# A graph network on one core: first-layer gathers without waits, degrees counted beside the first 336 scatters, and other indirect transfers kept two in flight

## The diff under test

The gathers of the first layer and of the attention pass are issued without waits and signal one semaphore per buffer. The degree counting moves out of the chunk loop and behind it, beside the first scatters, which become 336 in place of 224; it is written out chunk by chunk, and so no longer a loop. The first 336 scatters and the last 448 wait so that two are in flight; those between wait only when a chunk signals that it has landed. The side transfers of every dense pass (56 gathers, 56 scatters) are kept two in flight, where they used to be tied to TensorE's progress or free; the 56 side scatters of the first pass stay free. The third layer's gathers keep their pairs. The zero writes move from the ACT queue to the SP queue, `agg` is cleared on GpSimd, and the first layer's table is transposed one group ahead and written in five pieces.

```diff
-    HEAD, NEXT, PAUSE = 4 * GRP, 4 * GRP + 24, 20 * GRP
+    HEAD, NEXT, PAUSE = 6 * GRP, 6 * GRP + 24, (BT - 8) * GRP
+    PACED = [*range(HEAD // GRP), *range(PAUSE // GRP, BT)]
+    UNPACED = [c for c in range(BT) if c not in PACED]
...
-        def lane_of(lanes, t):
-            return lanes[t // BATCH % 2]
-
-        def lane_free(pool, lanes, t):
-
-            n = t // BATCH
-            if t % BATCH == 0 and n >= 2:
-                pool.wait_ge(lanes[n % 2], 16 * BATCH * (n // 2))
...
# dense_pass, the side gathers (the side scatters in the same way, but not in the first pass)
-                            if t and t % 4 == 0 and not scatters:
-                                pool.wait_ge(cells_used, LOAD0 + t // 2)
+                            landed = extra_in[t % 2]
+                            if t >= 2:
+                                pool.wait_ge(landed, at(landed, 16 * (t // 2)))
...
+        def chunk_landed(pool, c):
+
+            if c in PACED:
+                for k in range(2):
+                    pool.wait_ge(paced_out[k], 8 * GRP * (PACED.index(c) + 1))
+            else:
+                u = UNPACED.index(c)
+                pool.wait_ge(adj_out[u % 2], 16 * GRP * (u // 2 + 1))
+            pool.sem_inc(scattered, 1)
...
             for t in range(first, last):
-                lane_free(pool, adj_out, t)
-                if t % GRP == BATCH and t > GRP:
-                    pool.sem_inc(scattered, 1)
+                c = t // GRP
+                if c in PACED:
+                    n = PACED.index(c) * GRP + t % GRP
+                    done = paced_out[n % 2]
+                    if n >= 2:
+                        pool.wait_ge(done, 16 * (n // 2))
+                else:
+                    done = adj_out[UNPACED.index(c) % 2]
                 pool.indirect_dma_start(out=adj, ...)
+                if c and t % GRP == (2 if c in PACED and c - 1 in PACED else GRP - 1):
+                    chunk_landed(pool, c - 1)
...
# l0_pass; the attention pass likewise
-                                lane_free(pool, gathered, c * CH + t)
-                                row_gather(pool, rows[b][:, t, :], table_l0, idx[b][:, t:t + 1]).then_inc(lane_of(gathered, c * CH + t), 16)
+                                row_gather(pool, rows[b][:, t, :], table_l0, idx[b][:, t:t + 1]).then_inc(gathered[b], 16)
...
-                            one_hots(c)
                             if last:
                                 cells_of_edges(link)
...
                         scan(link, n_chunks - 1)
+                        for c in range(n_chunks):
+                            one_hots(c)
...
                                 one_chunk(2 * i + b, b, i)
-                                degrees(2 * i + b)
+                        for c in range(n_chunks):
+                            degrees(c)
```

More of the change, by code:

```diff
@@ L86, in gnn_kernel @@
     SLOTS = 4
-    BATCH = 2
-    assert C_MSG % (2 * BATCH) == 0
     TX = HL + T + HR
     assert TX % GRP == 0 and P * BT <= 32 * P and C_MSG == GRP
-    HEAD, NEXT, PAUSE = 4 * GRP, 4 * GRP + 24, 20 * GRP
+    HEAD, NEXT, PAUSE = 6 * GRP, 6 * GRP + 24, (BT - 8) * GRP
+    PACED = [*range(HEAD // GRP), *range(PAUSE // GRP, BT)]
+    UNPACED = [c for c in range(BT) if c not in PACED]
+    PAIR = 2
+    assert GRP % 2 == 0 and C_MSG % (2 * PAIR) == 0
     GROUPS = [(4 * g, min(4, NJ - 4 * g)) for g in range(-(-NJ // 4))]
@@ L180, in gnn_kernel @@
         s_write = signal("s_write")
+        agg_blank = signal("agg_blank")
         s_agg = signal("s_agg")
@@ L185, in gnn_kernel @@
         cells_turned = signal("cells_turned")
-        adj_out = [signal(f"adj_out{k}") for k in range(2)]
+        adj_out = [signal(f"adj_out{b}") for b in range(2)]
+        paced_out = [signal(f"paced_out{k}") for k in range(2)]
         scattered = signal("scattered")
@@ L205, in gnn_kernel @@
         sums_blank = signal("sums_blank")
-        extra_in = signal("extra_in")
-        over_out = signal("over_out")
+        extra_in = [signal(f"extra_in{k}") for k in range(2)]
+        over_out = [signal(f"over_out{k}") for k in range(2)]
         over_back = signal("over_back")
@@ L212, in gather_signals @@
         def gather_signals(tag):
-            return [signal(f"gathered_{tag}{k}") for k in range(2)]
-        def lane_of(lanes, t):
-            return lanes[t // BATCH % 2]
-        def lane_free(pool, lanes, t):
-            n = t // BATCH
-            if t % BATCH == 0 and n >= 2:
-                pool.wait_ge(lanes[n % 2], 16 * BATCH * (n // 2))
+            return [signal(f"gathered_{tag}{b}") for b in range(2)]
         def row_gather(pool, dest, table_ap, index):
@@ L271, in prepare @@
                 w_copied = signal("w_copied")
+                PIECES = 5
                 mid = slice(HL, HL + T)
@@ L289, in _ @@
                                                 base=0, pattern=[[-1, P]], channel_multiplier=1).then_inc(s_pool, 1)
+                        nc.gpsimd.memset(agg[:], 0.0).then_inc(agg_blank, 1)
                     @block.sync
@@ L305, in _ @@
                         sp.dma_start(src_rows, turn[:, mid]).then_inc(s_write, 16)
-                        sp.wait_ge(s_vdone, 2)
-                        sp.dma_start(table_l0.rearrange("(p j) f -> p j f", p=P), l0_rows[:]).then_inc(s_write, 16)
-                        sp.wait_ge(s_write, 32)
+                        for k in range(PIECES):
+                            g0, g1 = k * len(GROUPS) // PIECES, (k + 1) * len(GROUPS) // PIECES
+                            js = slice(GROUPS[g0][0], sum(GROUPS[g1 - 1]))
+                            sp.wait_ge(s_ev, at(s_ev, g1))
+                            sp.dma_start(table_l0.rearrange("(p j) f -> p j f", p=P)[:, js, :], l0_rows[:, js, :]).then_inc(s_write, 16)
+                        sp.wait_ge(s_write, 16 + 16 * PIECES)
                     @block.scalar
@@ L331, in _, with turn_rows @@
                         pe.wait_ge(x_in, 16)
-                        pe.wait_ge(w_copied, 48)
-                        linear_pe(pe, [x_cur], [wb], 112, pt, xt, po)
+                        def turn_rows(g):
+                            j0, nj = GROUPS[g]
+                            if g >= 2:
+                                pe.wait_ge(s_xt, at(s_xt, g - 1))
+                            nc.tensor.transpose(pt[g % 2][0:nj * D, 0:P], x_cur[:, j0:j0 + nj, :].rearrange("p j f -> p (j f)"),
+                                                ident[:]).then_inc(s_tp, 1)
+                        turn_rows(0)
+                        for g, (j0, nj) in enumerate(GROUPS):
+                            if g + 1 < len(GROUPS):
+                                turn_rows(g + 1)
+                            if g == 0:
+                                pe.wait_ge(w_copied, 48)
+                            pe.wait_ge(s_xt, at(s_xt, g + 1))
+                            if g >= 2:
+                                pe.wait_ge(s_ev, at(s_ev, g - 1))
+                            nc.tensor.matmul(po[g % 2][:, 0:nj * 112], xt[g % 2][0:nj * D, 0:P], wb[0:nj * D, 0:nj * 112],
+                                             start=True, stop=True).then_inc(s_mm, 1)
                     @block.vector
@@ L340, in _ @@
                         V.memset(wb[:], 0.0).then_inc(w_zero, 1)
+                        v.wait_ge(w_in, 14 * 16)
+                        link(V.tensor_scalar(wb[0:D, 8:64], wb[0:D, 8:64], R3, None, ALU.mult))
+                        V.tensor_scalar(wb[0:D, 64:88], wb[0:D, 64:88], R6, None, ALU.mult).then_inc(w_scaled, 1)
                         v.wait_ge(s_in, 144)
@@ L353, in _ @@
                         linear_out(v, l0_rows, 112, po)
-                        v.sem_inc(s_vdone, 1)
                         link(V.tensor_scalar(place_p[:], place_t[:], P - 1, None, ALU.bitwise_and))
@@ L412, in prepare @@
                 close(s_pool, 9)
-                close(s_vdone, 2)
-                close(s_write, 32)
+                close(s_vdone, 1)
+                close(s_write, 16 + 16 * PIECES)
                 linear_closed()
@@ L656, in _ @@
                         act.dma_start(over[:], over_rows.rearrange("(p t) f -> p t f", p=P)).then_inc(over_turned, 16)
-                        act.wait_ge(over_out, at(over_out, 16 * NS))
+                        for landed in over_out:
+                            act.wait_ge(landed, at(landed, 8 * NS))
                         act.dma_start(back[:], ov_rows.rearrange("(p j) f -> p j f", p=P)).then_inc(over_back, 16)
@@ L679, in _ @@
                         for t in range(NS):
-                            if t and t % 4 == 0 and not scatters:
-                                pool.wait_ge(cells_used, LOAD0 + (OV_R + 1) * SLICES + t // 2)
+                            landed = over_out[t % 2]
+                            if t >= 2 and not scatters:
+                                pool.wait_ge(landed, at(landed, 16 * (t // 2)))
```

(27 more changed lines are left out.)

16 lines of the change are left out of this document (4 added, 12 removed).

## What the kernel has to compute

```
x = _layernorm(x + _L0_gnn_ref(x, edge_index, edge_weight1, edge_attr_3, edge_attr_5, L0_gnn_W))
x = _layernorm(x + _L1_gnn_ref(src, dst, x, ...))      # h = cheb(h) twice, then GATv2
x = _layernorm(x + _L2_gnn_ref(x, src, dst, edge_attr_3, edge_attr_10, edge_weight, ...))
x = _layernorm(x + _L3_gnn_ref(x, edge_index))
# inside _cheb, twice per stage, with deg = number of edges that end in a node:
segment_sum((f * dinv)[src], dst, num_segments=n) * dinv
```

## Baseline

| what | value |
|---|---|
| time, median of 3 | 14048.06 us (14029.71 to 14098.76) |
| the profiled execution | 14072.66 us, span 14070.8 us |
| POOL busy | 7742.1 us, 55% of the span |
| PE busy | 5705.7 us, 41% |
| DVE busy | 5168.5 us, 37% |

### Its profile

One profiled execution on the slowest core, in us unless ns is written; L12 is line 12 of the kernel. 1 busy time (PEld: TensorE's weight loads), 2 busy tenths in 40 slices (PEclk: granted clock), 3 DMA queues, 4 the chain that ended last, 5 costly groups with the idle time before them and its releaser, 6 DMA issues. The chain is left out here.

```text
span 14070.8 us, 190052 instructions
## 1 busy us (share of the span) xinstructions
PE 5705.7 (41%) x81726; PEld 5107.8 (36%) x81726; DVE 5168.5 (37%) x5508; ACT 2183.2 (16%) x3067; POOL 7742.1 (55%) x7341
## 2 busy tenths in 40 slices
PE   1101010000000196887978000000006899997679
PEld 0000000000000095787878000000005788886568
DVE  5666666210000001010101132323316899997711
ACT  0111111000000000000000111111103555554300
POOL 4666666776667602203020777777675577876230
PEclk6555555555555598989998555555558999998889
DMA  4444444100000096777976111111110111111168
GB/s 143 154 154 154 154 154 165 32 10 0 20 4 8 8 360 236 292 276 280 346 286 256 38 39 34 39 34 39 25 24 21 37 40 40 40 40 32 35 250 334
DMA packets 532890, 1628.57 MB, mean 116 GB/s; under 512 B 249048, under 2 KB 331472, under 8 KB 440976
## 3 DMA queue, kind: packets, MB, share of 16 engines
q1 hardware_dynamic: 212928, 1145.92, 22.1%
q0 software_dynamic: 234368, 154.18, 5.9%
q10 hardware_dynamic: 84816, 316.94, 5.7%
HBM read 1265.79 MB, written 355.70 MB: 115 GB/s over the span
## 5 line engine op out<-in xcount | busy, mean ns | idle before, releaser
L225 POOL DMA_INDIRECT z_l<-table,idx_l x1568 | 1903.0, 1214 | 759.1 <-issue 483.8
L225 POOL DMA_INDIRECT g_l<-table_l,idx_l x1568 | 1608.4, 1026 | 781.6 <-issue 473.9
L225 POOL DMA_INDIRECT g_gat<-table,idx_gat x1568 | 1606.8, 1025 | 578.3 <-issue 542.9
L767 POOL DMA_INDIRECT adj<-worth,cell x1568 | 1549.1, 988 | 641.0 <-issue 620.6
L2087 PE MATMUL p_t<-prod,ident 128*128 128x192 f32 x9464 | 1789.3, 340 | 247.6 <-issue 153.6
L2087 PEld LDWEIGHTS p_t<-prod,ident 128*128 128x128 f32 x9464 | 1570.9, 195 | 321.5 <-issue 263.1
L639 PE MATMUL acc_cheb0a<-parts_cheb0a,cells_cheb 128*128 128x96 bf16 x12348 | 632.5, 208 | 1925.0 <-issue 1247.6
L639 PEld LDWEIGHTS acc_cheb0a<-parts_cheb0a,cells_cheb 128*128 128x128 fp8e3 x12348 | 560.6, 98 | 1998.1 <-issue 1318.7
L1751 PE MATMUL pr<-diag,ones 128*128 128x256 f32 x2 | 1.2, 715 | 2233.2 <-DVE diag L1769 2233.2
L2356 DVE TENSOR_TENSOR prod<-p_t,h_l 128x768 f32<-128x768 f32 x784 | 744.7, 950 | 304.6 <-remote 229.3
L1751 PEld LDWEIGHTS pr<-diag,ones 128*128 128x128 f32 x2 | 0.5, 313 | 2233.5 <-DVE diag L1769 2233.5
(11 more groups left out here) (470 smaller groups left out, 11014.2 us busy)
## 6 DMA issues: line engine op xcount, KB each, us to landing
cells_cheb<-adj SPq DMA_DIRECT2D x560, 1344.0 KB
adj<-zeros ACTq DMA_DIRECT2D x28, 7056.0 KB
cells_l<-adj SPq DMA_DIRECT2D x140, 1344.0 KB
cells_cheb<-adj SPq DMA_DIRECT2D x56, 672.0 KB
gat_rows<-prod_gat ACTq DMA_DIRECT2D x28, 952.0 KB
g_l<-table_l,idx_l POOLq DMA_INDIRECT x1568
start_rows<-zeros ACTq DMA_DIRECT2D x28, 896.0 KB
scanned_rows<-msg_l ACTq DMA_DIRECT2D x28, 896.0 KB
```

What stands on the lines that cost most here:

```text
L225: return pool.indirect_dma_start(out=dest, out_offset=None, in_=table_ap, in_offset=bass.IndirectOffsetOnAxis(ap=index, axis=0))
L767: pool.indirect_dma_start(out=adj, out_offset=bass.IndirectOffsetOnAxis(ap=cell[:, t:t + 1], axis=0), in_=worth[:, t:t + 1].bitcast(U8), i ...
```

## Timing with the edit

Run time went down by 2.0%.

The kernel after the change took 13,771.23 us (median of 10 runs, 13,671.03 to 13,836.06), against 14,060.36 us for the kernel before (10 runs). The ratio is 0.9795, with a 95% interval of 0.976 to 0.983: about 289 us faster, inside the range that was given, and short of the 500 us that the sum had promised. The profiled execution took 13,760.61 us.

The account below looks back on a forecast made before the run. GpSimd's indirect transfers, gathers then scatters, were taken to set the time until about 4,915 us. 14,048 - 330 - 420 + 275 - 10 gave about 13,560 us, between 13,250 and 13,900, with 0.87 for faster.

Parts of the forecast that it names:

- first layer's table earlier: Start of the first layer: the earlier table was to save another 10 us.
- degrees beside the 336 scatters: First layer's end: about 400 us of VectorE for the degrees should hide beside 336 scatters taking at least 470 us.
- scatters, two in flight: First layer's 784 scatters: an estimated 1.75 us each in place of 1.40, costing 275 us.
- side gathers of the first pass: First dense pass: side transfers, taken with the attention gathers, should change little, perhaps 10 us either way.
- rounds hidden beneath the last 448: First dense pass: TensorE runs beside the last 448 scatters, two in flight, hiding most rounds; about 420 us less.
- side transfers of the later passes: Later dense passes: side transfers, taken with the attention gathers, should change little, perhaps 10 us either way.
- attention: Attention gathers: taken with the side transfers, should change little, perhaps 10 us either way.
- the gathers, 1.3 us each: First layer: without landing waits and one-hot rows, a gather every 1.3 us; the stage shrinks by about 330 us.
- the way to a slower kernel: Degrees: scatters two in flight take 2.0 us, starve TensorE, degree matmuls crawl; about 16,000 us, chance of slower 0.08.

## Looking back

### Why the prediction was right, and where its sum was off

**The outcome.** The kernel became 289 us faster (ratio 0.9795, 0.976 to 0.983), and the forecast was "faster" at 13,560 us within 13,250 to 13,900.

The main cause of the gain is that TensorE stands less beside GpSimd's indirect transfers in the dense passes. From the side gathers of the first pass to the second pass it was 1,377.6 us before and 1,266.8 us after (111 less), and the later four passes are 112 us shorter. With the last 448 scatters alone put back to four in flight the second pass began 75 us later; with the side transfers of the later passes alone tied to TensorE's progress again, these passes took 126 us more.

The first layer gained next to nothing: its table came 21 us and its gathers 196 us sooner, and the stretch from the first scatter to the side gathers took 188 us more, 141 of them one wait for the degrees. Its two changes depend on each other. With the degree counting alone put back into the gather loop the second pass began 165 us later, with the gathers alone put back in pairs 88 us later, and the gather stage was then 2,486 and 2,400 us, both longer than the 2,381 us before.

In whole times these four, each put back alone, cost 80, 72, 170 and 65 us, in this order. Only the 170 us, of the degrees, stand clear: the other three intervals overlap with that of the kernel after, so there the stages of single traces carry the reading. These parts do not add up to the whole, as they interact.

**The sum, term by term** (us):

| term | predicted | measured | |
|---|---|---|---|
| first layer's table earlier | -10 | -21 | |
| gathers | -330 | -196 | a gather takes 1.39 us, not 1.3 |
| degrees beside the 336 scatters | 0 | +141 | did not hide |
| scatters, two in flight | +275 | +254 | 1.53 and 1.87 us each; see below |
| side gathers of the first pass | about 0 | +92 | 168 in place of 76; see below |
| rounds hidden beneath the last 448 | -420 | -412 | |
| side transfers of the later passes | about 0 | -112 | mis-sized |
| attention | about 0 | 0 | |
| third layer, code unchanged | - | -61 | scatter between executions |
| sum | -485 | -315 | the two traces differ by 312 |

**Right: most rounds of the first pass hide.** The prediction said that four scatters in flight starve TensorE, which then crawls at one matmul in 2.8 us, and two do not. The time from the last scatter to the second pass fell from 673 to 261 us. With the last 448 in pairs again, up to four in flight, the matmuls went one in 2.8 us until the scatters ended, and 639 us were left behind them. The net gain is only 75 us because the last 448 took 838 us instead of 628: pairs of scatters waited up to 7 us for the pair before, 58 waits and 202 us in all. TensorE in turn waited 411.0 us, in three waits, for loads of the matrix. A load waits for the chunks that it needs, so I read this as the scatters setting the time there; no run put it to the test.

**Right in size, in part by luck: the price of a scatter with two in flight.** 1.75 us was estimated for all 784, and no row stood behind it. The first 336 cost 1.53 us each, the last 448 1.87. But the price is not that of the number in flight alone. From 4,440 to 4,540 us, while nothing loaded the matrix, 68 scatters went in 100 us, or 1.47 us each; from 4,260 to 4,348 us, while the loads moved 349 GB/s, 25 of the side gathers went in 88 us, or 3.5 us each. How these slow transfers fall on the 56 side gathers and the last 448 scatters differs from trace to trace. In the kernel after they took 168 and 838 us, and much the same with the degrees put back; in three other runs 82 and 924 to 927 us. Together it was 1,004 to 1,009 us in all five, against 704 before, so only the sum of the two, +302 us, is firm; the first 336 scatters added 45 us to it.

**Wrong: the gathers, 1.3 us each.** The prediction took the waits for landing out, and the one-hots out of VectorE's way. The landing waits went (298 us), but 60 us came back as longer gathers and 42 us as "issue", so the stage shrank by 196 us, not 330; taking the one-hots out gave nothing by itself (2,400 us with pairs). A gather's own time rose from 1,026 to 1,064 ns on average: 173 of them took over 1.1 us, where it was 120, nearly all while VectorE was at work. The dearest are those that run into its scan, 29 in place of 27, which took 80 us more than as many usual gathers, where it was 52. The timeline of the kernel after shows one:

```profile
1541.41 0.94 POOL L220 DMA_INDIRECT g_l<-table_l,idx_l  x1 [0.30 <-issue]
1542.06 3.89 DVE L1010 TENSOR_TENSOR_SCAN zf_l<-mask_l,zf_l 128x1792 f32<-128x1792 f32 x1 [1.11 <-issue]
1542.66 4.05 POOL L220 DMA_INDIRECT g_l<-table_l,idx_l  x1 [0.30 <-issue]
...
1547.01 0.95 POOL L220 DMA_INDIRECT g_l<-table_l,idx_l  x1 [0.30 <-issue]
```

The gather that starts 0.6 us into VectorE's scan takes 4.05 us in place of 0.95, and ends 0.8 us after the scan. The Trainium skill, "SBUF — State Buffer", section "SBUF: two separate sides", says that VectorE and GpSimd share a port pair by an exclusive lock: a VectorE instruction in a two-port mode, or one with two inputs in SBUF against a GpSimd instruction that reads SBUF, holds it for its whole length, and the other engine is blocked. The scan reads two tensors in SBUF and the gather its index there, so by that rule the gather waits for the end of the scan, and this trace agrees (4.05 us against 0.95). That the lock is the cause is not shown beyond that.

**Wrong: the degrees hide beside the first 336 scatters.** The prediction set some 400 us of VectorE against at least 470 us of scatters. VectorE's time was right (112 pairs of one-hots at 3.58 us, 401 us), the pace was not. Behind free gathers the groups of 14 degree matmuls came 39 us apart from 2,341 to 2,498 us, and GpSimd then stood 141.3 us at the first layer's end, waiting for them. With all gathers in pairs this is gone, with only those of the last two of 28 chunks in pairs nearly so, and GpSimd gets past that point 529 and 527 us after its first scatter, in place of 656: then the degrees do hide. The latter kernel took 13,638.41 us, ratio 0.9672 to the kernel before (0.9588 to 0.9757). The prediction named such a crawl of the degrees as the way to a slower kernel, but laid it to the scatters with two in flight and let it last for the whole count; it comes from the gathers ahead of them, and is short.

**Mis-sized: the side transfers.** They were put, with the attention gathers, at 10 us either way, and no row of the later passes was read. But in each of the four TensorE stood 81 to 92 us before the change for "issue", in some 140 waits each, and 31 to 34 us after it. With the old waits put back alone it stood 81 to 93 us again, and the four passes grew by 126 us. Like the crawl, this idle time is "issue" beside GpSimd's transfers, and it was there to be read in the profile before.

**No cause of the change: the third layer.** Its code is the same, and it took 2,951 to 3,097 us in the profiles of the five experiments, so the 61 us between the two traces are within its scatter. Without them the traces differ by 251 us.

### What to carry to other kernels

Indirect transfers issued by GpSimd are not free for the other engines, even where these move no data: look for an engine idle for "issue" in small, equal waits, and try fewer transfers in flight there. Do it where the other engine is the one that ends last; where GpSimd itself ends last, let the transfers run free, and pace the final ones if the work behind them needs the other engines. Work that is moved beside a stage inherits the state in which the stage before it left the engines, so price it by its pace there, not by its busy time.

### What the runs showed of the hardware that was not expected

- TensorE's crawl beside free scatters is one instruction for each scatter: a weight load and a matmul took 2.8 us together beside scatters that came every 1.40 us. A second queue showed this pace. Behind the free gathers, in the kernel after, SyncE's queue took 15.5 us for twelve small transfers, one every 1.40 us, beside paced scatters that came every 1.5 us; with the last two chunks' gathers in pairs the same twelve went out in 5.7 us.
- The crawl outlasts the transfers that bring it. In the first pass of the kernel after, and with the degrees put back, it ended as the paced side gathers began; in the three other runs with the last 448 scatters paced it went on for 78 to 125 us beside paced transfers. This goes with the 168 us of the side gathers in the first two and the 82 us in the others: there hardly any of the matrix was loaded beside them.
- The Trainium skill, "Runtime: NRT & Kernel Launch", section "Instruction fetch mechanics", says that an engine's instructions come in blocks of 16 KiB through a DMA queue of its sequencer, and that the cost of a block's boundary is mostly hidden. The blocks show in these traces: the instruction queue q8 moved one packet of 16 KB from 3,630 to 3,980 us of the kernel after, while TensorE crawled through 250 instructions, and 22 from 4,180 to 4,340 us, while it ran through 5,818, or 264 each. So the crawl does not sit at the boundaries: it is a wait before each single instruction within a block. What makes it is not shown.
- The number in flight is not the whole of it. Gathers in pairs, up to four in flight, left the degrees alone, while scatters in pairs, up to four in flight, made the first pass crawl. In the degrees VectorE stood 35 us before each pair of one-hots, and the 14 matmuls of a group then ran in 1.32 us, so which engine is held there, and whether by the same thing, is open.
